# Selective scan: the last product of a block on GpSimd, and the output finished in place in PSUM

**Trace summary.** How to read it: one execution, slowest core, us unless ns; L and a number is a source line. 1 busy time by engine, 2 the same in 40 slices (tenths; PEclk the granted TensorE clock), 3 DMA queues, 4 the chain that set the end, 5 groups by cost and what they waited for, 6 DMA issues and landing times. The chain is left out here.

```text
span 1822.0 us, 23934 instructions
## 1 busy us (share of the span) xinstructions
PE 1604.1 (88%) x8390; PEld 1324.7 (73%) x8390; DVE 971.4 (53%) x1718; ACT 760.2 (42%) x1525; POOL 628.8 (35%) x618
## 2 busy tenths in 40 slices
PE   6799999999999688787999999999999988656459
PEld 5578888888888566665788888888888766634348
DVE  5525555555555664547234444444444556599762
ACT  5434444444443342445333343333333334344363
POOL 4524343443433200126233434343333310276212
PEclk9999999999999988889999999999999998788869
DMA  7400101110120360546310101101102046110030
GB/s 262 156 32 18 41 20 34 40 40 12 46 81 0 113 199 1 188 169 199 102 41 12 47 7 53 40 12 52 40 12 86 12 139 208 49 45 1 14 71 12
DMA packets 75605, 123.29 MB, mean 68 GB/s; under 512 B 6805, under 2 KB 42805, under 8 KB 71690
## 3 DMA queue, kind: packets, MB, share of 16 engines
q1 hardware_dynamic: 75530, 122.31, 20.7%
HBM read 102.86 MB, written 19.43 MB: 67 GB/s over the span
## 5 line engine op out<-in xcount | busy, mean ns | idle before, releaser
L67 PE MATMUL x_c_kp<-x_w_hi,x_ct_hi 128*128 128x512 f32 x512 | 210.9, 412 | 11.9 <-POOL x_ct_lo L756 8.5
L67 PE MATMUL x_c_vp<-x_w_hi,x_ct_hi 128*128 128x512 f32 x512 | 211.7, 413 | 2.0 <-ACT x_c_vv L613 2.0
L762 POOL TENSOR_TENSOR x_c_krr<-x_c_kms,minus_half 128x4 f32<-128x4 f32 x128 | 128.9, 1007 | 230.5 <-DVE x_c_kms L671 230.5
L613 ACT ACTIVATE x_c_vv<-x_c_vp 128x512 f32<-128x512 f32 x128 | 76.5, 597 | 300.5 <-PE x_c_vp L69 300.5
L69 PE MATMUL x_c_kp<-x_w_hi,x_ct_lo 128*128 128x512 f32 x512 | 201.7, 394 | 0.0
L68 PE MATMUL x_c_kp<-x_w_lo,x_ct_hi 128*128 128x512 f32 x512 | 200.9, 392 | 0.0
L69 PE MATMUL x_c_vp<-x_w_hi,x_ct_lo 128*128 128x512 f32 x512 | 200.8, 392 | 0.0
L68 PE MATMUL x_c_vp<-x_w_lo,x_ct_hi 128*128 128x512 f32 x512 | 200.0, 391 | 0.0
L756 POOL TENSOR_TENSOR x_ct_lo<-x_ct_raw,x_ct_hi 128x512 fp32r<-128x512 f32 x62 | 79.6, 1283 | 306.7 <-ACT x_ct_hi L599 306.7
L604 ACT ACTIVATE x_c_ksq<-x_c_kp 128x512 f32<-128x512 f32 x128 | 76.6, 598 | 213.8 <-PE x_c_kp L69 213.8
L767 POOL TENSOR_TENSOR x_c_k_lo<-x_c_kT,x_c_k_hi 128x512 fp32r<-128x512 f32 x114 | 146.7, 1287 | 0.0
(11 more groups left out here) (330 smaller groups left out, 3666.7 us busy)
## 6 DMA issues: line engine op xcount, KB each, us to landing
x_ct_raw<-ctxT SPq DMA_DIRECT2D x64, 256.0 KB, 3.5
x_o_raw<-wo SPq DMA_DIRECT2D x64, 256.0 KB, 6.0
x_q_raw<-wq SPq DMA_DIRECT2D x14, 1024.0 KB, 6.0
x_q_raw<-wkv SPq DMA_DIRECT2D x8, 1024.0 KB, 5.7
q_scratch<-x_ocur SPq DMA_DIRECT2D x32, 256.0 KB, 2.4
x_c_qcur<-q_scratch SPq DMA_DIRECT2D x16, 512.0 KB, 4.2
o_scratch<-x_ocur SPq DMA_DIRECT2D x16, 512.0 KB, 3.0
x_o_oraw<-o_scratch SPq DMA_DIRECT2D x32, 256.0 KB, 3.6
```

The source lines that it names most:

```text
L67: pe.matmul(out, a_hi, b_hi, start=first, stop=False)
L613: act.activation(vv[:, par, t, j * COLS:(j + 1) * COLS], vp[:], ACT.Copy).then_inc(v_done, 1)
L762: pool.tensor_tensor(krr[:, j, :], kms[:, j, :], c.minus_half[:, 0:GRP], ALU.pow).then_inc(krr_done, 1)
```

**Old kernel.**

| | before |
|---|---|
| median of 3 runs | 1823.29 us (1823.08 to 1825.19) |
| the profiled execution: own time, span | 1824.28 us, 1822.0 us |
| busy over the span: PE, DVE, ACT, POOL | 1604.1, 971.4, 760.2, 628.8 us |
| first scan instruction starts, last gated y ends | 1598.36, 1725.19 us |
| DVE busy in its scan and its C products there | 73.5 + 39.2 us |
| POOL busy in its x products there | 69.5 us |

**Task.**

```python
delta = jax.nn.softplus(dt @ Wdt.T + dt_bias)

def step(state, xs):
    d_t, B_t, C_t, u_t = xs
    dA = jnp.exp(d_t[..., None] * A)
    state = dA * state + (d_t * u_t)[..., None] * B_t[:, None, :]
    y_t = jnp.einsum('bdn,bn->bd', state, C_t)
    return (state, y_t)

_, ys = jax.lax.scan(step, init, xs)
y = jnp.swapaxes(ys, 0, 1) + u * D_param
y = y * jax.nn.silu(gate)
return y @ W_out.T
```

**Change tried.** In blocks 0 to 6 the scan of the last piece writes a tile hs in SBUF (two buffers), and GpSimd multiplies it by C into hc (`states`), behind the x of two blocks later. Block 7 keeps all four products on VectorE. The tile y1 is gone: u D + yp is written back to yp in PSUM, and the gating reads it there, so that TensorE gets yp back when the gating is done. The finishing of a block moves from behind the second to behind the third piece of the next block; ScalarE makes the high half of block k-2 behind the first piece of block k, and GpSimd the low half of block k-3 behind the x of block k.

```diff
-        y1 = sb("sc_y1", [P, 2, TOK])
+        hs = sb("sc_hs", [P, 2, PN, TOK])
...
+        LAST = PIECES - 1
...
                 if k >= 2:
-                    pe.wait_ge(y1_done, k - 1)
+                    pe.wait_ge(y2_done, k - 1)
                 for n in range(MN):
-                    if n % PN == 0:
-                        pe.wait_ge(hc_done, PIECES * k + n // PN + 1)
+                    if n == LAST * PN and k < MC - 1:
+                        pe.wait_ge(hp_done, k + 1)
+                    elif n % PN == 0:
+                        pe.wait_ge(hc_done, LAST * k + n // PN + 1)
...
                     last.then_inc(dA_done, 1)
-                if k:
-                    make_hi(k - 1)
+                    if k >= 2 and q == 0:
+                        make_hi(k - 2)
+            make_hi(MC - 2)
             make_hi(MC - 1)
...
+            def states(k):
+                pool.wait_ge(h_done, PIECES * k + LAST + 1)
+                if k == 0:
+                    pool.wait_ge(c_in[LAST], 16)
+                if k >= 2:
+                    pool.wait_ge(y_ready, k - 1)
+                pool.tensor_tensor(hc[:, k % 2, piece(LAST)], hs[:, k % 2], c_all[:, piece(LAST), :],
+                                   ALU.mult).then_inc(hp_done, 1)
...
+                if k >= 3:
+                    make_lo(k - 3)
                 if k >= 2:
-                    make_lo(k - 2)
+                    states(k - 2)
+            make_lo(MC - 3)
+            states(MC - 2)
             make_lo(MC - 2)
             make_lo(MC - 1)
...
-                dve.scalar_tensor_tensor(out=y1[:, k % 2], in0=u[:, k, :], scalar=Dp[:, k:k + 1], in1=yp[k % 2][:],
+                dve.scalar_tensor_tensor(out=yp[k % 2][:], in0=u[:, k, :], scalar=Dp[:, k:k + 1], in1=yp[k % 2][:],
...
-                dve.tensor_tensor(y2[:, k % 2], y1[:, k % 2], sg[:, k, :], ALU.mult).then_inc(y2_done, 1)
+                dve.tensor_tensor(y2[:, k % 2], yp[k % 2][:], sg[:, k, :], ALU.mult).then_inc(y2_done, 1)
...
+                    if q == LAST and k < MC - 1:
+                        if k >= 2:
+                            dve.wait_ge(hp_done, k - 1)
+                        dve.tensor_tensor_scan(hs[:, k % 2].rearrange("p n t -> p (n t)"), dA[at % 2][:],
+                                               x[:, k % 2, piece(q)].rearrange("p n t -> p (n t)"), 0.0,
+                                               ALU.mult, ALU.add).then_inc(h_done, 1)
+                        continue
                     if at:
-                        dve.wait_ge(hc_done, at)
+                        dve.wait_ge(hc_done, LAST * k + q)
...
-                    if k and q == 1:
+                    if k and q == 2:
                         finish(k - 1)
```

More of the change, by code:

```diff
@@ L1562, in stage_scan @@
         c_in = [sem(f"mp_c_in{q}") for q in range(PIECES)]
-        dA_done, reset, x_done, x0_done, h_done, hc_done, y_ready, y1_done, y2_done, hi_done, lo_done = (
+        dA_done, reset, x_done, x0_done, h_done, hc_done, y_ready, y1_done, y2_done, hi_done, lo_done, hp_done = (
             sem(f"sc_{n}") for n in ("dA_done", "reset", "x_done", "x0_done", "h_done", "hc_done", "y_ready",
-                                     "y1_done", "y2_done", "hi_done", "lo_done"))
+                                     "y1_done", "y2_done", "hi_done", "lo_done", "hp_done"))
+        LAST = PIECES - 1
         block = st.enter_context(nc.Block())
```

**Predicted.** VectorE was taken to set the pace of the scan. Product -9.1, start wait +3.5 and gating +0.4 summed to -5.2 us (-3.7 with slow matmuls); predicted 1817.8 us, range 1815.5 to 1820.5.

**Outcome.** The edit hardly moved the run time (-0.33%).

The changed kernel took 1817.2 us in the median of 6 runs (1813.93 to 1818.67), beside 1823.77 us before (1823.08 to 1825.19). The ratio is 0.9967, with a 95% interval of 0.9951 to 0.9982: faster by 6.6 us, within the stated range and 0.6 us from the stated time.

What follows compares the result with a forecast made beforehand.

Steps and rivals of the forecast that it cites:

- The main cause: In the scan, VectorE sets the pace; one C product less in 7 of 8 blocks shortens a block from 15.45 to about 14.15 us.
- The term for the product: On VectorE, one C product with its hand-over saves about 1.3 us a block, 9.1 us over seven blocks.
- The wait at the start: At block 0's finishing, VectorE waits 3.5 us because ten x products keep GpSimd busy until 1621.7 before its first C product.
- the case of slow matmuls: At block 0's sum, TensorE's first matmuls take 3.6 us, VectorE waits 5 us and the total is -3.7 us.
- The likeliest case: The forecast's main sum, -5.2 us, with TensorE at 2.0 us for block 0 and VectorE waiting 3.5 us.
- The gating: In each block, the gating reading from PSUM may cost 0.05 us more, 0.4 us in all.
- the way to end slower: GpSimd's C product and VectorE slow each other in SBUF; seven blocks each cost 1.5 us more, about 1834 us; slower 0.04.
- The steady blocks: GpSimd's C product ends 5.4 us after the last scan; VectorE asks for the sum about 11 us after it, without waiting.
- waits on ScalarE: Small waits of VectorE for ScalarE that go with the moved halves may give back up to 1 us.

**Why the time came out near the forecast, and which terms were off.**

In this section the C product is h times C for one piece of four states, the x products are delta u B, the finishing pass adds u D to TensorE's sum of a block, and the gating behind it multiplies by sg.

**The main cause holds.** The forecast said that VectorE sets the pace of the scan, and that one C product less on it in seven of eight blocks shortens the kernel. That product takes 1.22 us. A steady block fell from 15.45 to 13.95 us, and the scan from 128.38 to 122.54 us. With the seven products put back on VectorE, and all else of the change left in, the kernel took 1823.11 us, beside 1823.96 us for the kernel before, and its scan 129.17 us: the gain was gone.

**The term for the product was too small.** The forecast gave the product, with its hand-over, 1.3 us a block, 9.1 us in all. The timelines show 1.49 us (3.69 us from the fourth scan's start to the next scan's start became 2.20), 10.4 us in seven blocks. The scan alone lasts 2.29 us; in the changed kernel the scan behind the fourth one starts some 0.1 us before that one's end (1641.16 + 2.28 = 1643.44, next start 1643.36), while before the change the product started 0.03 us after its scan's end and the next scan 0.14 us after the product's (1659.16 + 1.22 = 1660.38, next start 1660.52). Mean lengths of instructions leave these hand-overs out; the distance between two starts has them.

**The wait at the start was too small in the sum.** The forecast saw that GpSimd has ten x products ahead of its first C product, and that VectorE would wait for the sum of block 0; it put 3.5 us in the sum, and 5 us for the case of slow matmuls. The wait was 5.33 us, the second case: TensorE had been idle for 12.49 us, ran at a granted clock of 0.50 (1.2 GHz), and 3.87 us lay between the C product's end and the finishing pass. At the last block of the kernel before, at a granted clock of 1.00, the same stretch took 2.09 us; so by an estimate 1.78 us of the wait are the slow clock, and the rest, 3.55 us, is what the forecast's sum had. The likeliest case should have had the slow matmuls, since the forecast's own chain left TensorE idle for about as long, and before the change its first eight matmuls, behind 10.85 us of idle time, had taken 3.55 us. The Trainium skill ("TensorE: Matmul & The Clock Gate", Part 1) says that the throttled state is the default and that activity releases it; the trace agrees, with 0.50 over 1615 to 1625 us, and 0.72 over the next 5 us, in which TensorE was busy throughout. With the C product of block 0 moved ahead of four x products in GpSimd's order (and the later ones ahead of one), and the same work, 0.63 us of wait was left, a block later, and the kernel took 1813.52 us: VectorE waits because of that order, and the slow clock lengthens the wait.

**The gating had the wrong sign.** The forecast gave the gating from PSUM 0.05 us more a block, 0.4 us in all, without a row for it. It costs nothing: its mean is 0.424 us, as the undisturbed gatings of before, and the finishing pass ahead of it is 0.01 us longer. One gating of before had taken 0.92 us, and that is gone: 0.5 us gained. Before, GpSimd was idle at seven of the eight gatings; with more work on GpSimd it is busy at five of the eight. With y1, the sum with u D, back in a tile in SBUF the gatings of four blocks took 1.04 to 1.33 us, each ending 0.28 us after the GpSimd instruction in flight, the scan was 3.91 us longer and the kernel took 1822.61 us. So the in-place finishing by itself gains at most that one gating, but the moved product pays little without it. The Trainium skill ("SBUF — State Buffer", "Who interferes with whom") says that a VectorE instruction with two SBUF inputs contends with a GpSimd instruction that reads SBUF, and that the second to issue blocks until the first is done; these rows agree. The forecast named contention in SBUF, between GpSimd's C product and VectorE, as the way to end slower, and did not name the gating there; VectorE's own C products and scans have an input in PSUM, and their lengths did not change (1.224 us and 2.29 us).

**The steady blocks went as forecast.** GpSimd's C product took 2.349 us, like its x product, and ended 5.4 us after the scan it waits for (1643.44 to 1648.85); VectorE asked for the sum 11.2 us after that scan and did not wait. The up to 1 us that the forecast kept for waits on ScalarE did not come: one such wait of 0.5 us stands in the trace before and after.

The sum of the measured terms: -10.4 + 5.3 - 0.5 = -5.6 us, and another -0.2 us in block 0, where the fourth scan writes another tile than the third and no longer waits for the third's product (3.55 us between their starts, before 3.75); the scan shows -5.84. That the forecast's -5.2 was near it is partly luck: the gain that was 1.3 us too small and the gating's wrong sign (0.9 us) were offset by the wait that was 1.8 us too small. The time that the forecast named, 1817.8 us, is also 0.3 us lower than its own sum gives from the 1823.29 us then known. The median fell by 6.6 us; the 0.7 us more than the scan shows lie inside the spread of the runs and were not traced to a cause.

**What to carry to other kernels.**

When work moves to a helper engine, look at two places and not at its busy share alone: what stands ahead of the first such piece in that engine's order, and which short instructions of the busy engine wait for the helper's once it works all the time. Measure what one piece costs by the distance between the starts of its neighbours, not by its length. Where the consumer of the moved piece has been idle for long, count its first work at its slow rate.

**What was unexpected of the hardware.**

A gating of 0.42 us on VectorE with both inputs in SBUF took up to 1.33 us when a GpSimd product of 2.35 us was in flight, and ended 0.28 us after it; with one of the inputs in PSUM it took 0.42 us beside the same products. The mean of GpSimd's x products was nearly the same in both cases (2.352 and 2.357 us); only the one product that began while a gating with two SBUF inputs was still running took longer, 2.53 us.
